# Step zero of a two-step graph diffusion: the order of TensorE's, VectorE's and ScalarE's work on one tile is rearranged

## The diff under test

All of it concerns step zero; step one keeps its order.

- TensorE: the turning of Xa's own rows (`turn_own`) is moved behind the neighbour sum of the following tile and its flag count; the multiplication by U is parted. The part with Xf and Xb (`times_u(0, 4)`) stays, and the part with Xa and the queries and keys (`rest_of_z`) goes into the next body, behind the turning of the second chunk.
- VectorE: the masking pass is issued before the answer of the flags is waited for; `add_z` goes from behind `bracket` and `spread` to behind the first two takes of the logits.
- ScalarE: the Relu and Sign passes 0 to 5 stand in pairs behind the copies of chunk 1, chunk 3 and `fbT` instead of singly; the copy of the turned own rows goes behind passes 4 and 5; the copies of queries and keys go from chunk 1 to chunk 3.

```diff
--- before.py
+++ after.py
@@ -866,7 +866,7 @@
             def _(act):
                 act.wait_ge(S("search_consts"), 1)
 
-                STEPS = ((), (0,), (1,), (2, 3), (4,), (5,)) if first else ((), (6, 7), (), (8, 9), (), (11,))
+                STEPS = ((), (0, 1), (), (2, 3), (), (4, 5)) if first else ((), (6, 7), (), (8, 9), (), (11,))
                 relus = Chain(act, "step_relu_sum", base=sum(sum(LEVELS[q]) for q in range(s)))
                 signs = {}
 
@@ -904,6 +904,11 @@
 
                 def body(i):
                     j, k, m = i + 1, i + -1, i + 2
+                    def own_turned(k):
+
+                        act.wait_ge(S("xoT_psum"), k.n + 1)
+                        nc.scalar.activation(zt[:, 4:6, :].rearrange("p k c -> p (k c)"), bank[4][:, D:2 * D], ACT.Copy).then_inc(S("xoT"), 1)
+
                     def queries_keys(q):
 
                         act.wait_ge(S("z_psum"), q.n + 1)
@@ -918,7 +923,7 @@
                             act.wait_ge(S2("pt_psum")[sl], use + 1)
                             act.wait_ge(S2("pt_used")[sl], use)
                             nc.scalar.activation(pt[sl][:, 0:n * P], pt_ps[sl][:, 0:n * P], ACT.Copy).then_inc(S2("pt")[sl], 1)
-                        if first and c == 1 and (k + -1).inside(T):
+                        if first and c == NT - 1 and (k + -1).inside(T):
                             queries_keys(k + -1)
                         if not first and c == 1 and (k + -1).inside(T):
                             y = k + -1
@@ -952,11 +957,13 @@
                         act.wait_ge(S("z_psum"), k.n)
                         nc.scalar.activation(zt[:, 0:4, :].rearrange("p k c -> p (k c)"), bank[7][:, :], ACT.Copy,
                                              scale=(1.0 / SCALE if first else 1.0)).then_inc(S("fbT"), 1)
-                        act.wait_ge(S("xoT_psum"), k.n + 1)
-                        nc.scalar.activation(zt[:, 4:6, :].rearrange("p k c -> p (k c)"), bank[4][:, D:2 * D], ACT.Copy).then_inc(S("xoT"), 1)
+                        if not first:
+                            own_turned(k)
                     if j.inside(T):
                         for n in STEPS[NT + 1]:
                             sums(j, n)
+                    if first and k.inside(T):
+                        own_turned(k)
                     if m.inside(T):
                         if first:
                             exponentials(m)
@@ -1055,7 +1062,6 @@
                     bracket(K)
                     if first:
                         spread(i + -1)
-                        add_z(i + -2)
                     for v in range(VERIFIED[s]):
                         towards(cur[:, 0:1], AIM[s])
                         ch.link(nc.vector.scalar_tensor_tensor(out=below[:, 0:N], in0=p, scalar=cur[:, 0:1], in1=p,
@@ -1075,6 +1081,8 @@
                         ch.add(nc.vector.max(cand[:, 8 * g:8 * g + 8], below[:, g * W8:(g + 1) * W8]))
                     ch.all_done()
                     take_logits(i + 2, 0, 2)
+                    if first:
+                        add_z(i + -2)
                     pool_of = cand
                     for r in range(R // 8):
                         ch.link(nc.vector.max(top[:, 8 * r:8 * r + 8], pool_of[:, 0:8 * G]), hold=True)
@@ -1126,8 +1134,8 @@
                         ch.link(nc.vector.tensor_tensor(unsettled[:, :], none[:, :], flaw[:, :], ALU.max), hold=True)
                     dve.sem_inc(S("unsettled"), 1)
                     if first:
+                        ch.add(nc.vector.scalar_tensor_tensor(out=p, in0=p, scalar=left_max[:, :], in1=p, op0=ALU.is_gt, op1=ALU.mult))
                         answer(i, 1)
-                        ch.add(nc.vector.scalar_tensor_tensor(out=p, in0=p, scalar=left_max[:, :], in1=p, op0=ALU.is_gt, op1=ALU.mult))
                     else:
                         for g in range(G):
                             d = below[:, g * W8:(g + 1) * W8]
@@ -1323,8 +1331,35 @@
                     nc.tensor.matmul(bank[0][0:1, n:n + 1], unsettled[:, :], ones8[:, 0:1], start=True, stop=True)\
                         .then_inc(S("any_psum"), 1)
 
+                def turn_own(k):
+
+                    pe.wait_ge(S2("xo")[k.slot], k.use + 1)
+                    pe.wait_ge(S("xoT"), k.n)
+                    for c in range(KD):
+                        last = nc.tensor.transpose(bank[4][:, D + c * P:D + (c + 1) * P], xo_sb[k.slot][:, c * P:(c + 1) * P], ident[:, :])
+                    last.then_inc(S("xoT_psum"), 1)
+
+                def times_u(q0, q1):
+
+                    for q in range(q0, q1):
+                        last = nc.tensor.matmul(bank[7][:, 0:D], zt[:, q, :], u_sb[:, q // KD, q % KD, :], start=(q == 0), stop=(q == 5))
+                    return last
+
+                def rest_of_z(k):
+
+                    pe.wait_ge(S("xoT"), k.n + 1)
+                    last = times_u(4, 6)
+                    if first:
+                        for n, w in enumerate((wq_sb, w3_sb)):
+                            for c in range(KD):
+                                last = nc.tensor.matmul(bank[7][0:DA, D + n * P:D + (n + 1) * P], w[:, c, :], zt[:, 4 + c, :],
+                                                        start=(c == 0), stop=(c == KD - 1))
+                    last.then_inc(S("z_psum"), 1)
+
                 def body(i):
                     k, m = i + -1, i + 2
+                    if first and not k.inside(T) and (k + -1).inside(T):
+                        rest_of_z(k + -1)
                     if k.inside(T):
 
                         p = pb[k.third]
@@ -1361,6 +1396,8 @@
                         for c in range(NT):
                             if c + 1 < NT:
                                 transposes(c + 1)
+                            if first and c == 0 and (k + -1).inside(T):
+                                rest_of_z(k + -1)
                             if c >= 2 and m.inside(T):
                                 logits(m, c - 2, c - 1)
                             product(c)
@@ -1379,11 +1416,8 @@
                                 q = n * KD + c
                                 last = nc.tensor.transpose(bank[7][:, q * P:(q + 1) * P], src[k.slot][:, c * P:(c + 1) * P], ident[:, :])
                         last.then_inc(S("fbT_psum"), 1)
-                        pe.wait_ge(S2("xo")[k.slot], k.use + 1)
-                        pe.wait_ge(S("xoT"), k.n)
-                        for c in range(KD):
-                            last = nc.tensor.transpose(bank[4][:, D + c * P:D + (c + 1) * P], xo_sb[k.slot][:, c * P:(c + 1) * P], ident[:, :])
-                        last.then_inc(S("xoT_psum"), 1)
+                        if not first:
+                            turn_own(k)
                     if i.inside(T):
                         if not first:
                             pe.wait_ge(S("fb_loaded"), 32)
@@ -1399,18 +1433,12 @@
                         last.then_inc(S("sx_psum"), 1)
                         count_flags(i, 0)
                     if k.inside(T):
-
+                        if first:
+                            turn_own(k)
                         pe.wait_ge(S("fbT"), k.n + 1)
-                        pe.wait_ge(S("xoT"), k.n + 1)
-                        for q in range(6):
-                            last = nc.tensor.matmul(bank[7][:, 0:D], zt[:, q, :], u_sb[:, q // KD, q % KD, :],
-                                                    start=(q == 0), stop=(q == 5))
-                        if first:
-                            for n, w in enumerate((wq_sb, w3_sb)):
-                                for c in range(KD):
-                                    last = nc.tensor.matmul(bank[7][0:DA, D + n * P:D + (n + 1) * P], w[:, c, :], zt[:, 4 + c, :],
-                                                            start=(c == 0), stop=(c == KD - 1))
-                        last.then_inc(S("z_psum"), 1)
+                        times_u(0, 4)
+                        if not first:
+                            rest_of_z(k)
                 step_sweep(pe, body)
 
     diffusion_step(0)
```

## The program it belongs to

```python
def _adj_from_feats(Xa, W1, W2, W3):            # keys of the nucleus: 90% of each row's softmax
    logits = (Xa @ W1) @ W2 @ (Xa @ W3).T
    idx = jnp.argsort(-logits, axis=1)
    csum = jnp.cumsum(jax.nn.softmax(take_along_axis(logits, idx, 1), axis=1), axis=1)
    keep = inverse_sort(arange(n) < sum(csum < 0.9, axis=1) + 1)
    return jax.nn.softmax(jnp.where(keep, logits, -jnp.inf), axis=1)

h = relu(layernorm(x)); x = x + (A @ (h @ W + b)) / deg          # first layer
h = relu(layernorm(x)); X = h                                    # second layer
S = adj + eye;  Rf = S / S.sum(1);  Rb = S / S.sum(0)[:, None]
Xf = Xb = Xa = X;  Z = 0
for s in range(2):                                               # the two diffusion steps
    A = _adj_from_feats(Xa, W1, W2, W3)
    Xf = Rf @ Xf;  Xb = Rb @ Xb;  Xa = A @ Xa
    Z = Z + (Xf @ U1[s] + Xb @ U2[s] + Xa @ U3[s])
out = x + layernorm(X + Z) * gamma + beta
```

## The kernel as it stood

| what | value |
|---|---|
| time, median of 3 runs | 2398.31 us (2397.7 to 2399.26) |
| span of the profiled execution | 2397.4 us |
| TensorE (PE) busy | 1968.8 us, 82% |
| VectorE (DVE) busy | 1946.8 us, 81% |
| ScalarE (ACT) busy | 1708.7 us, 71% |
| GpSimd (POOL) busy | 873.0 us, 36% |
| DMA, mean | 70 GB/s |

### Profiler output for the unedited kernel

One profiled execution on the slowest core, in us unless ns is written; L12 is line 12 of the kernel. 1 busy time (PEld: TensorE's weight loads), 2 busy tenths in 40 slices (PEclk: granted clock), 3 DMA queues, 4 the chain that ended last, 5 costly groups with the idle time before them and its releaser, 6 DMA issues. The chain is left out here.

```text
span 2397.4 us, 33017 instructions
## 1 busy us (share of the span) xinstructions
PE 1968.8 (82%) x10002; PEld 1296.6 (54%) x10002; DVE 1946.8 (81%) x6082; ACT 1708.7 (71%) x1806; POOL 873.0 (36%) x1438
## 2 busy tenths in 40 slices
PE   2999753999999999999945979798888888888883
PEld 1555322666666666666623555565655556555552
DVE  6777657788888888888647888988888888898885
ACT  4443236888888888888437888888887888888840
POOL 2000042344444444444433353443435344343423
PEclk9999876999999999999977999999898999999996
DMA  6777221011111111111160001001010100101023
GB/s 229 280 282 289 95 97 36 28 50 50 50 50 48 50 50 46 39 43 50 41 228 18 21 21 40 21 21 41 21 40 21 41 21 21 41 21 40 20 70 125
DMA packets 65726, 167.62 MB, mean 70 GB/s; under 512 B 7037, under 2 KB 45307, under 8 KB 61947
## 3 DMA queue, kind: packets, MB, share of 16 engines
q1 hardware_dynamic: 65530, 165.43, 19.9%
HBM read 117.95 MB, written 47.45 MB: 69 GB/s over the span
## 5 line engine op out<-in xcount | busy, mean ns | idle before, releaser
L1352 PE MATMUL banks<-xa,pt 128*128 128x256 f32 x2704 | 683.3, 407 | 126.0 <-ACT pt L920 125.9
L1352 PEld LDWEIGHTS banks<-xa,pt 128*128 128x128 f32 x2704 | 533.4, 203 | 283.3 <-ACT pt L920 139.6
L896 ACT ACTIVATE junk_a<-pb_all,minus_t 128x3327 f16<-128x3327 f32 x151 | 463.9, 3072 | 150.1 <-POOLq L823 147.5
L901 ACT ACTIVATE junk_a<-pb_all,minus_t 128x3327 f16<-128x3327 f32 x151 | 463.3, 3068 | 2.6
L1398 PE MATMUL banks<-region,at 128*128 128x512 f16 x2028 | 450.4, 381 | 0.0
L808 POOL TENSOR_SCALAR over<-over,points 128x1 f32<-128x1 f32 x151 | 164.7, 1091 | 740.5 <-ACT junk_a L901 740.4
L1398 PEld LDWEIGHTS banks<-region,at 128*128 128x128 f16 x2028 | 199.5, 98 | 231.1 <-issue 6.0
L1206 DVE TENSOR_SCALAR_CACHE_REDUCE pb_all<-banks 128x1024 f32<-128x1024 f32 x260 | 210.9, 849 | 96.6 <-PE banks L1317 93.8
L1317 PE MATMUL banks<-keys,qs 64*128 64x512 f32 (+1 forms) x832 | 199.8, 576 | 90.8 <-DVE pb_all L1206 50.2
L1344 PE MATMUL banks<-ident,pb_all 128*128 128x128 f32 x1352 | 191.7, 291 | 54.5 <-DVE pb_all L1137 34.4
L1075 DVE MAX8 junk_v<-below 128x8 f32<-128x208 f32 (+1 forms) x624 | 222.5, 432 | 2.2
(11 more groups left out here) (222 smaller groups left out, 2914.1 us busy)
## 6 DMA issues: line engine op xcount, KB each, us to landing
at<-adjT_d SPq DMA_DIRECT2D x52, 832.0 KB, 4.9
region<-in_adj_dram SPq DMA_DIRECT2D x25, 1663.5 KB, 7.9
adjT_d<-at SPq DMA_DIRECT2D x26, 832.0 KB, 3.9
fb_d<-fb_sb SPq DMA_DIRECT2D x26, 256.0 KB, 2.0
region<-fb_d SPq DMA_DIRECT2D x2, 3328.0 KB, 18.1
y_d<-y_sb SPq DMA_DIRECT2D x50, 128.0 KB, 1.9
x_d<-pb_all SPq DMA_DIRECT2D x1, 3328.0 KB, 10.4
qs<-q_d SPq DMA_DIRECT2D x104, 32.0 KB, 4.2
```

Of the source, the lines that this page charges most:

```text
L896: nc.scalar.activation(junk_a[:, 0:w], pb[u][:, 0:w], ACT.Relu, scale=sign, bias=t, accum_out=over[u][:, 0:1])\
L901: nc.scalar.activation(junk_a[:, 0:w], pb[u][:, 0:w], ACT.Sign, scale=sign, bias=t, accum_out=over[u][:, 1:2])\
L1352: last = nc.tensor.matmul(bank[4][:, 0:D], pt[sl][:, t * P:(t + 1) * P], xa[:, t0 + t, :], start=(t0 + t == 0), stop=(t0 + t == T - 1))
```

## Timing with the edit

Faster: a run takes 1.5% less time than it did.

| what | before | after |
|---|---|---|
| time of the whole kernel, median | 2398.01 us (2397.11 to 2399.26, 4 runs) | 2361.76 us (2360.5 to 2362.97, 4 runs) |
| ratio to before | 1 | 0.9845, 95% interval 0.9831 to 0.9859 |
| span of the profiled execution | 2397.4 us | 2358.7 us |
| first to last masking pass of step zero (25 periods) | 776.8 us | 740.9 us |

The kernel became 36.3 us faster, and the stretch of step zero is shorter by 35.9 us, so all of the gain lies there. The new stretch is read from the summary of the masking pass's line after the change (count, durations in ns, first and last start); 1147.5 - 406.6 = 740.9 us. The same summary of before has 410.9 and 1187.7.

What follows compares the result with a forecast made beforehand. The prediction took ScalarE, waiting only for GpSimd, to set step zero's pace, with TensorE's limit meeting it at 29.7 us a tile; 1.5 us saved over 24 steady tiles gives 36 us, hence 2363 us, range 2352 to 2382 us.

Steps and rivals of the forecast that it cites:

- ScalarE sets the pace and waits for nobody but GpSimd, 4.3 us a tile: Step zero: ScalarE's 26.9 us busy plus 4.3 us waiting for GpSimd's next bisection point make the tile period.
- VectorE's wait for the flags is not on the path: Step zero: this wait, 2.8 us a tile, does not bound; the masking pass put in it only adds slack, mostly freeing GpSimd.
- ScalarE's idle time falls from 4.3 to 2.5 us a tile: Step zero: copies of chunks 2 and 3, queries, keys, product and fbT let GpSimd work under them; about 2.5 us remains.
- Moving TensorE's work fills its two waits, up to 1.9 us a tile: Step zero: waits for the first turned chunk, 1.2 us, and the scaled product, 0.7 us, go from each tile.
- The two limits meet at 29.7 us: Step zero: TensorE's 29.25 us plus 0.4 us of gaps makes 29.7 us a tile; ScalarE lands at about the same.
- The strongest way to the other side: ScalarE's pairs wait for GpSimd and TensorE's fbT and chunk 3: idle 5 us, period 31.9 us, time 2415 us; slower 0.04.

## Review

### Why the forecast time was right and one of its reasons wrong

**The main cause.** Before the change, GpSimd's first operation after the last Sign pass of a tile stood still while VectorE's masking pass, which reads two inputs from SBUF, was running: 1.55 us instead of 0.27. VectorE's search pass waits for GpSimd's point, so it and VectorE's later bisection pass began 1.0 to 1.3 us late. The later pass, again with two inputs in SBUF, then held up GpSimd after the first Sign pass of the next tile (1.63 us), and ScalarE waited 2.7 us for that point. With only the masking pass moved ahead of the flags' answer this second hold-up shrank to 0.34 us of GpSimd's operation and 1.5 us of ScalarE's wait, and the kernel took 2369.2 us, 28.7 us less than 2398.0 and four fifths of the change's 36.3. With the pass left in its place but replaced by one of nearly the same length with one input in SBUF, the 25 periods of step zero shrank from 776.8 to 748.3 us, the same as by the move (748.1). A VectorE operation of the same kind with one of its inputs in PSUM did not hold the GpSimd cast beside it, which took its usual 0.40 us. So it is not VectorE's order as such that cost the time, but GpSimd held behind that pass.

The Trainium skill has this rule in "SBUF — State Buffer", sections "Who interferes with whom" and "Summary: rules for kernel authors": a VectorE instruction with two SBUF inputs contends with a GpSimd instruction that reads SBUF, and the one that comes second waits until the first is done. This case's traces agree: 1.55 us beside the two-input pass, 0.27 us beside the one-input pass.

**The time: right, and in part by luck.** The forecast added up 36 us from ScalarE's shorter idle time and TensorE's filled waits and nothing from the masking pass. With only the masking pass put back into its old place, the changed kernel took 2384.0 us, so these other parts by themselves gained 14.0 us of 2398.0 and not 36. The masking pass, which the sum held at nothing, made up the rest.

**ScalarE sets the pace and waits for nobody but GpSimd, 4.3 us a tile: right as far as it goes.** Its busy time of 26.9 us and this wait add up to the period. But GpSimd was late because of two VectorE passes, so VectorE's order stood in the same loop.

**VectorE's wait for the flags is not on the path; moving the masking pass adds slack and mostly frees GpSimd from standing behind it: wrong, and the step that failed.** Its second half names the mechanism, but the forecast gave it no price and counted it as slack. The pass was worth 22.2 us in the changed kernel (2384.0 against 2361.8 us) and 28.7 us alone. The trace had the numbers to see it by: the same one-element operation, 0.27 us at one point of the tile and 1.55 and 1.63 us at two others, each ending just behind a long VectorE pass.

**ScalarE's idle time falls from 4.3 to 2.5 us a tile, because other copies lie under GpSimd's work: the value right, the reason mostly wrong.** After the change ScalarE waits 27.6 us for GpSimd and 27.2 and 25.3 us for TensorE in step zero (the last holds 5.4 us of one wait at the start), over 24 or 25 tiles about 1.1 + 1.1 + 0.8, which is 3.0 as a mean, and 0.7 + 1.1 + 0.7 = 2.5 in a steady tile. But with ScalarE's old order in the changed kernel its two waits for GpSimd were already down to 1.4 + 1.5 = 2.9 us in a steady tile, and the time was 2367.5 us. The new order is worth 5.8 us; it mostly trades a wait for GpSimd (80.0 us in all with the old order) for waits on TensorE.

**Moving TensorE's work fills its two waits, up to 1.9 us a tile: the waits went, the price was small.** The waits for the first chunk (28.7 us) and the scaled product (15.9 us) are gone, but the second had fallen to 3.7 us with the masking pass's move alone. And 0.9 us a tile came back as a wait for VectorE's branch on the flag, which used to run under the masking pass and now follows it. The moves on TensorE, with `add_z` and the copy of the own rows, are the difference between the kernel with the masking pass moved alone (2369.2 us) and the changed kernel with ScalarE's old order (2367.5 us), 1.7 us.

**The two limits meet at 29.7 us: the value right, its terms not.** The 25 periods give 740.9 / 25 = 29.64 us. The forecast's sum for TensorE was 29.25 us of work and an estimated 0.4 us of gaps. In the period measured after, TensorE was busy 28.72 us and idle 0.98 us: the two errors cancel, and no run says why the busy time fell by 0.5 us. With 1.0 us of TensorE's work left out of each tile the kernel took 2357.0 us, 4.8 us less where TensorE as the sole limit would have given 17 to 24 us; ScalarE's wait for GpSimd rose from 27.6 to 43.5 us instead. So TensorE alone does not hold the period there.

**The strongest way to the other side: ScalarE's pairs of passes wait for TensorE too: did not come, but it exists.** ScalarE's new order without the other parts took 2498.4 us. In its trace the addition on VectorE that waits for the copies of queries and keys (`add_z`) stood ahead of the later bisection pass and stopped VectorE for 3.6 us a tile, and TensorE, idle for 4 us behind it, went on at a granted clock of 0.50 for about 6 us in the tile read. The forecast described waits of ScalarE for TensorE that grow, which is what that run showed, but took them to arise from the pairs alone. The change moves that addition behind the first takes of the logits, where it did not wait in the steady tiles.

### What to carry to other kernels

When a tiny GpSimd operation takes several times its usual duration in a trace, look at what VectorE does at that moment: if it ends with a long pass of two SBUF inputs, its duration is mostly a wait. Where GpSimd's answer is on the path, moving that pass or giving it one input can pay; here either took about 28.5 us off step zero. Look at GpSimd's shortest and longest duration of one line before calling a VectorE pass slack. When a copy is moved later in one engine's order, move what waits for it in the other engines' orders too; half of such a pair made this kernel 4% slower.

### What the runs showed of the hardware

- GpSimd's operation on one element a partition took 0.27 us alone and beside a VectorE pass with one SBUF input (3.60 us). When it began beside a pass with two (3.66 to 3.69 us), it took 0.34 us (masking pass moved alone) to 3.05 us (ScalarE's new order alone), the longer the more of the pass was left, and ended 0.12 to 0.15 us behind the pass in every tile looked at.
- Larger GpSimd operations do the same: the cast L848 took 3.79 us when it began 0.15 us after VectorE's search pass (trace of before, first line), and 0.40 us in the changed kernel, where it began 0.07 us ahead of that pass. There the next operation was held in its place, 4.30 us for one that took 1.03 us before, so the hold-up had moved and not gone.

```profile
634.76 3.79 POOL L848 CAST fb_sb<-xf_sb 128x256 f16<-128x256 f32 x1 [0.32 <-POOL points L820]
```
```profile
619.44 0.40 POOL L848 CAST fb_sb<-xf_sb 128x256 f16<-128x256 f32 x1 [0.32 <-POOL points L820]
...
619.51 3.80 DVE L1030 SCALAR_TENSOR_TENSOR below<-pb_all,points 128x3327 f32<-128x3327 f32 x1 [1.47 <-POOLq L825]
...
619.83 4.30 POOL L849 TENSOR_SCALAR xk_sb<-xb_sb,kappa 128x256 f32<-128x256 f32 x1
```

- In the kernel with ScalarE's new order alone TensorE's granted clock was 0.50 for about 6 us of one tile, after it had stood idle for 4 us; in the kernels before and after, which had no such gap in their steady tiles, it was 1.00.

- VectorE's reading of a flag and its branch, from the small memset behind the copied answer to TensorE's start, took 1.3 us when nothing covered it:

```profile
617.98 0.06 DVE L1174 MEMSET tick<- 1x1 f32 x1
...
619.38 0.24 PE L1331 MATMUL banks<-ones,unsettled 128*1 128x1 f32 x4 [0.98 <-DVEq L1267]
```
